# A fused attention and expert kernel: sliding-window scores by full-array fp32 products instead of stacked bf16 parts

### Which function is being tuned?

```python
qkv = x @ qkv_w.T + qkv_b                       # (8, 512, 384), 16 heads of 8
attn = einsum('bhnd,bhmd->bhnm', q, k) * 8**-0.5
rel = pos[None, :] - pos[:, None]
attn = attn + slopes[:, None, None] * rel
attn = where(abs(rel) >= 32, -inf, attn)
attn = where(rel > 0, -inf, attn)
out = einsum('bhnm,bhmd->bhnd', softmax(attn), v) @ proj_w.T + proj_b
x = layernorm(x + out)
top2, idx = top_k(sigmoid(x @ gate_w + gate_b), 2); top2 /= sum(top2)
y = einsum('bsei,eid->bsed', silu(x @ wg_e) * (x @ wu_e), wd_e)   # all experts
x = layernorm(x + mlp(x, shared) + sum(top2 * y[idx]))
```

### What does the change do?

- The split into parts, the two HBM tensors, the stores and the stacking loads are gone.
- k is written by ScalarE into `k_groups`: 4 groups of 4 heads, of which group g fills only the rows 32g to 32g+31 of its slice and the rest stays zero. q is written four times into `q_heads`, each time scaled by 8**-0.5 on the rows of one head of every group and by zero on the others.
- A block's scores are one fp32 product: 128 rows by 128 (4 heads x 32 queries) by 256 (4 groups x 64 keys); a step has 4 of these instead of 64. The PSUM tile has the block outside the group now.
- The products with v run over the four blocks inside, so neighbours go to different columns of the array; before, the group ran inside.
- The normalization of x1 goes from VectorE (L676) to ScalarE, with a small extra product on GpSimd for its shift.
- The orders TURN, FILL and DRAIN are all new (TURN is shown).

```diff
-PARTS = 3
-ROWS = PARTS * PARTS * HD
...
 TURN = dict(
-    PE=[("scores", 0), ("logits",), ("down", 5), ("logits_t",), ("gate_w", 0), ("qk",), ("down", 6), ("up", 0),
-        ("scores", 1), ("pv", 0), ("gate_w", 1), ("down", 7), ("down", 8), ("up", 1), ("gates_t",),
-        ("gate_w", 2), ("scores", 2), ("up", 2), ("gate_w", 3), ("pv", 1), ("scores", 3), ("gate_w", 4),
-        ("up", 3), ("down", 0), ("up", 4), ("gate_w", 5), ("pv", 2), ("up", 5), ("down", 1), ("gate_w", 6),
-        ("up", 6), ("pv", 3), ("gate_w", 7), ("heads_t",), ("down", 2), ("proj",), ("gate_w", 8), ("up", 7),
-        ("v",), ("down", 3), ("down", 4), ("up", 8), ("x1_t",)],
-    ACT=[("scores", 0), ("logits",), ("logits_t",), ("silu", 0), ("exp", 0), ("scores", 1), ("qk",),
-        ("silu", 1), ("part0",), ("exp", 1), ("silu", 2), ("gates_t",), ("scores", 2), ("silu", 3), ("keep",),
-        ("split",), ("exp", 2), ("silu", 4), ("scores", 3), ("silu", 5), ("exp", 3), ("silu", 6), ("silu", 7),
-        ("heads_t",), ("silu", 8), ("store",), ("v", 0), ("v", 1), ("v", 2), ("x1_t",), ("v", 3)],
-    DVE=[("scores", 0), ("router", 0), ("router", 1), ("exp", 0), ("silu", 0), ("router", 2), ("up", 0),
-        ("scores", 1), ("router", 3), ("silu", 1), ("pv", 0), ("up", 1), ("exp", 1), ("silu", 2),
-        ("residual",), ("scores", 2), ("up", 2), ("silu", 3), ("pv", 1), ("exp", 2), ("up", 3), ("silu", 4),
-        ("scores", 3), ("up", 4), ("silu", 5), ("up", 5), ("exp", 3), ("pv", 2), ("silu", 6), ("up", 6),
-        ("pv", 3), ("norm",), ("silu", 7), ("proj",), ("up", 7), ("x1",), ("silu", 8), ("up", 8), ("x1_t",)],
-    POOL=[("scores", 0), ("exp", 0), ("scores", 1), ("part0",), ("exp", 1), ("scores", 2), ("split",),
-        ("exp", 2), ("gate", 1), ("scores", 3), ("gate", 2), ("exp", 3), ("gate", 3), ("norm",), ("gate", 4),
-        ("proj",), ("xb",), ("gate", 5), ("gate", 6), ("gate", 7), ("gate", 8)],
+    PE=[("scores", 0), ("logits",), ("gate_w", 0), ("logits_t",), ("scores", 1), ("up", 0), ("down", 5),
+        ("gate_w", 1), ("down", 6), ("down", 7), ("gates_t",), ("gate_w", 2), ("up", 1), ("scores", 2), ("up", 2),
+        ("qk",), ("gate_w", 3), ("pv", 0), ("down", 8), ("scores", 3), ("gate_w", 4), ("up", 3), ("pv", 1),
+        ("down", 0), ("gate_w", 5), ("down", 1), ("pv", 2), ("gate_w", 6), ("up", 4), ("pv", 3), ("up", 5),
+        ("heads_t",), ("down", 2), ("proj",), ("gate_w", 7), ("down", 3), ("v",), ("up", 6), ("down", 4),
+        ("up", 7), ("gate_w", 8), ("up", 8), ("x1_t",)],
+    ACT=[("scores", 0), ("logits",), ("silu", 0), ("logits_t",), ("silu", 1), ("scores", 1), ("gates_t",),
+        ("silu", 2), ("exp", 0), ("exp", 1), ("scores", 2), ("silu", 3), ("exp", 2), ("q", 0), ("keep",),
+        ("silu", 4), ("scores", 3), ("silu", 5), ("exp", 3), ("q", 1), ("q", 2), ("q", 3), ("silu", 6), ("k",),
+        ("heads_t",), ("silu", 7), ("store",), ("v", 0), ("v", 1), ("x1",), ("silu", 8), ("v", 2), ("x1_t",),
+        ("v", 3)],
+    DVE=[("scores", 0), ("router", 0), ("router", 1), ("silu", 0), ("router", 2), ("router", 3), ("silu", 1),
+        ("up", 0), ("scores", 1), ("up", 1), ("exp", 0), ("silu", 2), ("exp", 1), ("scores", 2), ("residual",),
+        ("pv", 0), ("silu", 3), ("up", 2), ("exp", 2), ("silu", 4), ("scores", 3), ("up", 3), ("pv", 1),
+        ("silu", 5), ("exp", 3), ("pv", 2), ("up", 4), ("silu", 6), ("pv", 3), ("norm",), ("up", 5), ("proj",),
+        ("up", 6), ("silu", 7), ("up", 7), ("silu", 8), ("x1_t",), ("up", 8)],
+    POOL=[("scores", 0), ("scores", 1), ("exp", 0), ("exp", 1), ("scores", 2), ("exp", 2), ("gate", 1),
+        ("scores", 3), ("gate", 2), ("exp", 3), ("gate", 3), ("gate", 4), ("norm",), ("gate", 5), ("proj",),
+        ("gate", 6), ("gate", 7), ("xb",), ("gate", 8)],
...
-PRE_STEPS = ("qk", "part0", "split", "v", "xb")
+PRE_STEPS = ("qk", "q", "k", "v", "xb")
...
-    q_dram = nc.dram_tensor("q_parts", [PARTS, HD * H, N], BF16, kind="Internal").ap()
-    k_dram = nc.dram_tensor("k_parts", [2 * PARTS - 1, HD * H, N], BF16, kind="Internal").ap()
...
-        q_bias = sb("q_bias", [128, 1])
+        head_rows = sb("head_rows", [128, HG])
+        q_scale, q_bias = sb("q_scale", [128, HG]), sb("q_bias", [128, HG])
...
-        qk = sb("qk", [128, 2, N])
-        rest = sb("rest", [128, 2, N])
-        parts = sb("parts", [128, PARTS, 2, N], BF16)
-        q_stack = sb("q_stack", [ROWS, H, N], BF16)
-        k_stack = sb("k_stack", [ROWS, H, N], BF16)
+
+
+        k_groups = sb("k_groups", [128, G, N])
+        q_heads = sb("q_heads", [128, SB, HG, W])
...
-        sc = pb("sc", [128, G, SBT, 2 * W])
+        sc = pb("sc", [128, SBT, G, 2 * W])
...
-            def store_parts(b):
-                if not is_first(b):
-                    sp.wait_ge(stack_in, STACK * b)
-                    apart(sp)
-                sp.wait_ge(part2_done, b + 1)
-                apart(sp)
-                for dram, n in ((q_dram, PARTS), (k_dram[0:PARTS], PARTS), (k_dram[PARTS:], PARTS - 1)):
-                    sp.dma_start(dram.rearrange("n p t -> p n t"), parts[:, 0:n, 0 if dram is q_dram else 1, :])\
-                        .then_inc(parts_out, 16)
-
-            def stack(b):
-
-                sp.wait_ge(parts_out, PARTS_OUT * b + PARTS_OUT)
-                apart(sp)
-                if not is_first(b):
-                    sp.wait_ge(sc_mm, 4 * b)
-                    apart(sp)
-                one = PARTS * HD
-                q_rows, k_rows = (dram.rearrange("n (d h) t -> (n d) (h t)", h=H) for dram in (q_dram, k_dram))
-                for n in range(PARTS):
-
-                    for dst, src in ((q_stack, q_rows[0:one, :]), (k_stack, k_rows[n * HD:n * HD + one, :])):
-                        sp.dma_start(dst[n * one:(n + 1) * one, :, :].rearrange("p h t -> p (h t)"), src)\
-                            .then_inc(stack_in, 16)
-
-            store_parts(0)
             load_xt(1)
-            stack(0)
             load_x(1)
-            store_parts(1)
             load_xt(2)
-            stack(1)
             load_x(2)
             spread_gates(0)
-            store_parts(2)
             load_xt(3)
-            stack(2)
             load_x(3)
             with sp.Fori(1, B - 3) as i:
                 spread_gates(i)
-                store_parts(i + 2)
                 load_xt(i + 3)
-                stack(i + 2)
                 store(i - 1)
                 load_x(i + 3)
             spread_gates(B - 3)
-            store_parts(B - 1)
-            stack(B - 1)
             store(B - 4)
...
+            pool.memset(k_groups[:, :, :], 0.0).then_inc(const_pool, 1)
...
-                    elif step[0] == "part0":
-                        pool.wait_ge(part0_done, bp + 1)
-                        pool.tensor_tensor(rest[:, :, :], qk[:, :, :], parts[:, 0], ALU.subtract).then_inc(rest_done, 1)
-                    elif step[0] == "split":
-                        pool.wait_ge(part1_done, bp + 1)
-                        pool.tensor_tensor(parts[:, 2], rest[:, :, :], parts[:, 1], ALU.subtract).then_inc(part2_done, 1)
...
                     elif step[0] == "proj":
-                        pool.wait_ge(ln1, 4 * ba + 3)
+                        pool.wait_ge(ln1, 4 * ba + 4)
                         pool.tensor_tensor(rstd1[:, :], rstd1[:, :], minus_half[:, :], ALU.pow).then_inc(rstd1_done, 1)
+                        pool.wait_ge(rstd1_done, 2 * ba + 1)
+                        pool.tensor_tensor(shift1[:, :], shift1[:, :], rstd1[:, :], ALU.mult).then_inc(rstd1_done, 1)
...
-                    elif kind == "qk":
+                    elif kind == "k":
+                        act.wait_ge(k_mm, bp + 1)
+                        if not first_pre:
+                            act.wait_ge(sc_mm, 4 * bp)
+                        for g in range(G):
+                            r = slice(32 * g, 32 * (g + 1))
+                            last = act.activation(k_groups[r, g, :], m1[r, :], ACT.Identity, bias=bqkv[r, 1:2])
+                        last.then_inc(k_out, 1)
+                    elif kind == "q":
+                        h = step[1]
                         act.wait_ge(q_mm, bp + 1)
                         if not first_pre:
-                            act.wait_ge(rest_done, bp)
-                        act.activation(qk[:, 0, :], m0[:, :], ACT.Identity, bias=q_bias[:, 0:1],
-                                       scale=SCALE).then_inc(q_out, 1)
-                        act.wait_ge(k_mm, bp + 1)
-                        act.activation(qk[:, 1, :], m1[:, :], ACT.Identity, bias=bqkv[:, 1:2]).then_inc(k_out, 1)
-                    elif kind == "part0":
-                        act.wait_ge(q_out, bp + 1)
-                        act.wait_ge(k_out, bp + 1)
-                        if not first_pre:
-                            act.wait_ge(parts_out, PARTS_OUT * bp)
-                        act.activation(parts[:, 0], qk[:, :, :], ACT.Copy).then_inc(part0_done, 1)
-                    elif kind == "split":
```

(159 more changed lines are left out.)

18 lines of the change are left out of this document (7 added, 11 removed).

### What did one profiled run look like?

One profiled execution on the slowest core, in us unless ns is written; L12 is line 12 of the kernel. 1 busy time (PEld: TensorE's weight loads), 2 busy tenths in 40 slices (PEclk: granted clock), 3 DMA queues, 4 the chain that ended last, 5 costly groups with the idle time before them and its releaser, 6 DMA issues.

```text
span 479.9 us, 13505 instructions
## 1 busy us (share of the span) xinstructions
PE 343.9 (72%) x5352; PEld 268.7 (56%) x5352; DVE 316.9 (66%) x700; ACT 179.0 (37%) x380; POOL 233.7 (49%) x187
## 2 busy tenths in 40 slices
PE   4113563998399777998499949985798767985883
PEld 1003452577267664777377737774576646773572
DVE  0203533985679684987589767978498759776672
ACT  3603224442436153444344353525262533331231
POOL 3303821465627661576436652757158623463082
PEclk9565585899789995999699978998699959997998
DMA  6681175077702982097606870398109720800350
GB/s 194 207 168 34 62 184 111 1 159 204 168 5 59 243 177 75 3 211 198 138 0 142 228 180 0 83 238 172 56 10 255 157 63 5 177 5 20 76 120 27
DMA packets 32029, 55.34 MB, mean 115 GB/s; under 512 B 2880, under 2 KB 20096, under 8 KB 30848
## 3 DMA queue, kind: packets, MB, share of 16 engines
q1 hardware_dynamic: 32000, 54.93, 47.5%
HBM read 44.17 MB, written 10.75 MB: 114 GB/s over the span
## 4 chain that ended last, share of the span: by engine, by line
DMA 39%; DVE 19%; PE 15%; issue 10%; POOL 9%; SPq 5%; ACT 3%; DVEq 0%; POOLq 0%; ACTq 0%
DMA k_stack<-k_parts 25%; DMA k_parts<-parts 14%; PE pd L740 5%; POOL parts L429 4%; SPq L350 3%; DVE ga L617 3%; DVE pt L649 2%; POOL sf L414 2%; DVE sf L639 2%; SPq L335 2%; PE sc L796 2%; POOL p_prev L421 1%; DVE mx L643 1%; DVE y L688 1%; PE m L708 1%
## 5 line engine op out<-in xcount | busy, mean ns | idle before, releaser
L434 POOL TENSOR_TENSOR hid<-hid,gate_rows 128x512 f32<-128x512 f32 x64 | 80.7, 1274 | 48.6 <-DMA gate_rows<-gates_scratch 34.9
L468 ACT ACTIVATE th<-pg 128x512 f32<-128x512 f32 (+1 forms) x72 | 42.9, 596 | 129.2 <-PE pg L710 129.2
L815 PE MATMUL bank<-vbd,p_own 128*32 128x36 f32 x1024 | 62.0, 206 | 26.6 <-POOL p_prev L421 18.1
L414 POOL TENSOR_TENSOR sf<-sf,mx 128x512 f32<-128x512 f32 x32 | 33.5, 1047 | 95.2 <-DVE mx L643 95.2
L815 PEld LDWEIGHTS bank<-vbd,p_own 128*32 128x32 f32 x1024 | 58.2, 116 | 35.5 <-issue 35.4
L421 POOL TENSOR_TENSOR p_prev<-pt,alibi_prev 128x512 f32<-128x512 f32 x32 | 56.2, 1756 | 41.4 <-DVE pt L649 41.4
L740 PEld LDWEIGHTS pd<-wd,hid 128*128 128x128 f32 x512 | 69.2, 207 | 8.9 <-issue 4.3
L740 PE MATMUL pd<-wd,hid 128*128 128x128 f32 x512 | 71.0, 291 | 1.2 <-POOL hid L434 1.2
L819 PE MATMUL bank<-vbd,p_prev 128*32 128x36 f32 x960 | 60.4, 203 | 0.0
L624 DVE SCALAR_TENSOR_TENSOR hid<-ga,pu 128x512 f32<-128x512 f32 (+1 forms) x72 | 49.1, 682 | 15.1 <-PE pu L710 14.1
L819 PEld LDWEIGHTS bank<-vbd,p_prev 128*32 128x32 f32 x960 | 57.1, 117 | 0.0
(11 more groups left out here) (97 smaller groups left out, 643.3 us busy)
## 6 DMA issues: line engine op xcount, KB each, us to landing
gate_rows<-gates_scratch SPq DMA_DIRECT2D x32, 512.0 KB, 8.1
q_stack<-q_parts SPq DMA_DIRECT2D x24, 384.0 KB
k_stack<-k_parts SPq DMA_DIRECT2D x24, 384.0 KB
q_parts<-parts SPq DMA_DIRECT2D x8, 384.0 KB, 8.7
k_parts<-parts SPq DMA_DIRECT2D x8, 384.0 KB, 9.1
xtin<-in_xt SPq DMA_DIRECT2D x8, 256.0 KB, 9.2
xtv<-in_xt SPq DMA_DIRECT2D x8, 256.0 KB, 9.0
xin<-in_x SPq DMA_DIRECT2D x8, 256.0 KB, 9.5
```

The costliest lines, as they stand in the source:

```text
L414: pool.tensor_tensor(flat, flat, mx[:, t % 2, :].rearrange("p (a w) -> p a w", w=1) .broadcast_to([128, G * SBT, W]), ALU.subtract).then_i ...
L434: pool.tensor_tensor(hid[:, j, :], hid[:, j, :], gate_rows[:, j - 1, :], ALU.mult).then_inc(gated, 1)
L468: act.activation(th[0:rows, j % 2, :], pg[0:rows, :], ACT.Tanh, scale=0.5).then_inc(tanh_out, 1)
L815: last = pe.matmul(dst, p_own[:, t % 2, g, s, :], vbd[:, b_, g].rearrange("p h d -> p (h d)"), start=True, stop=(b_ == 0), tile_position=( ...
```

### How long did it take before?

| what | before |
|---|---|
| median of 3 (lowest to highest) | 483.09 us (481.69 to 483.25) |
| span of the profiled execution | 479.9 us |
| busy: PE / DVE / POOL / ACT | 343.9 / 316.9 / 233.7 / 179.0 us |
| chain of waits, largest | k_stack<-k_parts 25%, k_parts<-parts 14% |
| chain of waits by engine | DMA 39%, DVE 19%, PE 15%, issue 10%, POOL 9% |
| first scores of each batch start at | 37.8, 79.8, 131.5, 184.1, 235.6, 286.4, 338.6, 389.2 us |
| x1_t of the last batch ends, drain begins | about 437 us |
| DMA traffic | 55.3 MB, 115 GB/s |

### What was expected?

Transfers were taken to hold every turn before, TensorE and the chain through attention after. Start and fill to near 58, seven turns of 318 and a drain of 42 were summed to about 415, lowered to 412 us, range 394 to 434.

### Did it help?

The edit saved 16.7% of the run time.

| what | before | after |
|---|---|---|
| median | 483.06 us | 402.94 us |
| ratio after / before, 95% interval | | 0.833 (0.830 to 0.836) |
| span of the profiled execution | 479.9 us | 401.4 us |
| first scores start (batch 0) | 37.8 us | 26.7 us |
| fill turn | 42.0 us | 35.0 us |

What follows compares the result with a forecast made beforehand.

Steps and rivals of the forecast that it cites:

- Transfers alone give back only some 2.5 us a turn: Steady turn: 50.8 us with transfers, 48.4 in the last turn with attention; removing only the transfers gives some 2.5 us.
- The fp32 product: Attention scores: four fp32 products of 256 columns cost about 2.0 us a step against 0.69, 5 us more a turn.
- TensorE's turn: TensorE's work in a steady turn: 43 to 44 us needed after the change, 41.6 busy before.
- a step's products with v: Attention's products with v: overlapping on different array columns, about 0.9 us a step instead of 1.7, 3 less a turn.
- Turns of 45.5 us: Steady turns after the change: expected at 45.5 us, with TensorE and the chain through attention deciding; seven give 318.
- x1 takes 4.9 us on VectorE, 2 on ScalarE: Normalization of x1: TensorE's wait holds 4.9 us of it on VectorE; ScalarE should do it in about 2.
- ScalarE stays far from full: ScalarE's load in a turn: gains four q and four k evictions and still stays far from full.
- Start, fill and drain: Outside the steady turns: first scores at about 26 us, fill turn about 32, drain keeps its 42.
- The sum: Whole kernel: first full turn near 58, seven turns 318, drain 42, about 415 us; 412 for a shorter first full turn.

### Why was the prediction right, and which steps missed?

Predicted were 412 us (394 to 434) and faster; measured were 402.9. A turn is one round of the kernel's pipeline over the batches, a step a quarter of a batch's attention.

**The main cause.** The change removed the round trip of q and k through HBM, and made the turn that was hidden behind it shorter; the second is the larger part. With only the transfers from the second batch on taken away, the old kernel fell from 482 to about 461 us, its turns from 51.5 to 48.9 us. That kernel still stacked the first batch. The 11 us by which the first scores start earlier (37.8 to 26.7 us), because they wait for no stack, are therefore the transfers' too, as the traces read: about 32 of the 80 us. The other 48 are a shorter fill turn (40.4 us without the transfers, 35.0 after) and above all steady turns of 42.5 instead of 48.9 us. In the new kernel, putting back the old order of the steady turn costs 26 us (429.4), and putting back the old loop of the products with v, in which neighbours go to the same columns of the array, costs 20 us (422.5). These two weren't undone together, so their sum is not to be taken as exact, and the new order wasn't tried in the old kernel.

**"Transfers alone give back only some 2.5 us a turn": right in size, in part by luck.** It was read from one stretch, the last turn with attention, where nothing is stacked and which still took 48.4 us. The run without transfers gave 48.9 us. But that stretch ran on to the drain's first product, 1.4 us past the end of the transposes of x1 (`x1_t`, 436.20 us), where a steady turn's work ends, and the last turn has no q, k and v of a next batch to do: without transfers it took 48.0 us and the steady ones 48.9. The two errors have opposite signs and in part cancel.

**The fp32 product was oversized, and so was TensorE's turn.** I put 2.0 us on a step's scores, from the 1.02 us that one row shows for a product of 512 columns. Rows of matmuls overlap; the price is the distance between starts. The row that starts at 242.12 us in the kernel before is followed by the next group's at 242.98, 0.86 us later, and four products of 256 columns measured 1.62 us. For a step's products with v I said 0.9 us; it was 0.66. They go to four different column groups of the array in turn and overlap. (The Trainium skill, TensorEngine Tiling (Array Packing), Key Properties, says that different tiles can load weights and multiply in parallel; 1.7 us against 0.66 for the same 32 products agrees.) TensorE is busy for 39.3 us a turn instead of my 43 to 44. The clock had no term in that sum either: TensorE's 41.6 us before were measured at a mean of 0.90 and the turn after ran at 1.00, for an estimated 1.9 of these 4 us.

**"Turns of 45.5 us": too long by 3, and the new order had no term.** I treated the order as given. With the old order the new kernel's turns average 46.7 us (from 109.65 to 343.31 us, five turns), near my figure; the new order took them to 42.5. Two waits shrink with it: GpSimd's for the expert gates, which make a round trip through HBM (33.0 us in 8 waits with the old order, 18.4 us in one with the new), and TensorE's for x1, the normalized sum behind attention (17.1 us in 8 waits, 4.1 in one). Some turns in the old order also ran at a clock of 0.93 instead of 1.00. How the gain divides among these isn't shown.

**"x1 takes 4.9 us on VectorE, 2 on ScalarE": the wrong reason for a gain.** The prediction took the 4.9 us for the price of the four operations and wanted them on ScalarE. With them back on VectorE in the new kernel they took 1.70 us, and the kernel 401.8 us, as fast. TensorE's wait for x1 did go, from 28.3 us in 8 waits to 4.1 in one; but with x1 back on VectorE it was 2.0 us in one, and with x1 on ScalarE in the old order 17.1 in 8, so in the new order it goes whichever engine does the work. The wait in the kernel before (us in total, times, longest):

```profile
PE m L844 <- DVE x L676: 28.3, 8, 3.7
```

Most of the 4.9 us had been waiting: in the fill turn of the kernel before three of the four operations took 0.34 us and one, beside a product on GpSimd, 1.21; over the whole kernel the mean of one was 1.16. In the timeline of the kernel before they ran from 277.12 to 282.00 us, and GpSimd beside them:

```profile
276.98 1.27 POOL L407 TENSOR_TENSOR xb<-xin,pbias 128x512 f32<-128x512 f32 x1
278.22 3.71 POOL L434 TENSOR_TENSOR hid<-hid,gate_rows 128x512 f32<-128x512 f32 x3
```

The Trainium skill, SBUF — State Buffer, "Who interferes with whom", says that VectorE and GpSimd share one pair of ports as an exclusive lock, that whichever issues first holds it for the whole instruction against a VectorE operation in a two-port mode, which `tensor_scalar` can enter, and that a VectorE operation with two SBUF inputs contends with GpSimd's reads. The rows agree, and so does the 195 ns router operation that lasted 1.94 us beside GpSimd when the new loop was put into the old kernel.

**"ScalarE stays far from full": true and beside the point.** It is busy for 25.8 of 42.5 us. But q and k have one buffer each, so their eight evictions can't start before a batch's last scores are done, and then they stand in ScalarE's order ahead of what the end of the turn needs. The chain of waits in one turn of the new kernel:

```profile
261.70 1.29 ACT q_heads L449 x2
...
263.03 0.78 ACT q_heads L449
...
264.84 0.68 ACT k_groups L442
...
266.93 0.70 ACT ot L464
...
267.75 1.15 PE m L797 x8
...
270.13 1.64 ACT ob L482 x4
```

From 261.7 to 280 us the chain is mostly ScalarE: q, k, ot, the output, v and x1. Score products in fp32r, a cheaper and less exact form, took 4.7 us of TensorE's work out of a turn at full clock and gained 0.6 us of it (398.7 us in all), while the old loop of the products with v added 4.2 us and cost 3.1. As I read it, TensorE and the path over ScalarE are about equally long now. The last turn, which evicts no q, k and v, took 40.2 us from `x1_t` to `x1_t`; TensorE is also busy for 2.9 us less there (36.4), so that turn by itself doesn't tell the two apart. That ScalarE holds the second half is read from the trace; no run relieved it.

**Start, fill and drain.** First scores at 26.7 us (said: 26). The fill turn took 35.0 us (said: 32); it runs at a mean clock of 0.75. Its attention chain was not simply freed by dropping the transfers, as the prediction had it: with these alone gone it still took 40.4 us. The drain took 40.4 (said: 42, unchanged; its order was new too).

**The sum.** The text added 58, 318 and 42 to "about 415"; they make 418. It then went down to 412 because the first full turn would be shorter; that turn took 44.2 us (61.43 to 105.62), longer than the steady 42.5. So the 412 came closer to the measured time by a reason that doesn't hold. The error of the 418 is 19 us too much for seven turns (299.4 measured), 3.6 too little up to the first full turn (61.6 against 58) and 1.6 too much for the drain, which gives the span of 401.4 us. How much of the turns' error is the mis-sized products, how much the order and how much the clock wasn't separated.

### What carries over to other kernels?

When a transfer fills the chain of waits, look for a turn of the same kernel that doesn't have it: here that gave the value of removing it (2.5 us of 51.5) before anything was built. Cut both turns at the same event, and allow for the other work that such a turn lacks. Price matmuls by the distance between the starts of groups, and try a saving in the schedule it will live in: the same loop over the products with v was worth 20 us in one kernel and cost 9 us in the other, and four VectorE operations that took 4.9 us together took 1.7 in another place.

### What did the runs show of the hardware?

- Products of 128 rows by 32 columns by 36 on fp32: 32 of them took 1.7 us when neighbours used the same 32 columns of the array and 0.66 us when they took turns over four groups of columns.
- A small VectorE operation that started during a long GpSimd operation ended with it: 1.94 us instead of 0.195.
- A saving on TensorE can go with a lower granted clock. In the profiled executions the new loop of the products with v, put into the kernel before, took the mean from 0.86 to 0.83, and with fp32r scores one turn began with 6.1 us at 0.62 where the kernel after had 1.00. It isn't in every turn or execution: other turns with fp32r scores ran at 1.00, though TensorE had idled as much ahead of them.
- The mean clock alone says little about the time of a kernel that waits for transfers: executions of the kernel before at 0.94 and 0.86 took 480.6 and 482.1 us.
